# Spreading v over the key rows with DMAs through HBM, an order of its own for the first step, and a re-arranged end

**Profiler page.** How to read it: one execution, slowest core, us unless ns; L and a number is a source line. 1 busy time by engine, 2 the same in 40 slices (tenths; PEclk the granted TensorE clock), 3 DMA queues, 4 the chain that set the end, 5 groups by cost and what they waited for, 6 DMA issues and landing times.

```text
span 566.8 us, 12568 instructions
## 1 busy us (share of the span) xinstructions
PE 550.4 (97%) x4408; PEld 442.3 (78%) x4408; DVE 372.5 (66%) x897; ACT 354.3 (63%) x1090; POOL 209.7 (37%) x239
## 2 busy tenths in 40 slices
PE   8999989999999999999999999999999999999985
PEld 7998868777878778777878779777878777877763
DVE  3556875876768675876768675886768666544552
ACT  1304157874778557874778557874778567856791
POOL 2363462354415362254424362253424252201230
PEclk9999999999999999999999999999999999999998
DMA  6750000000000000000000000000000000000000
GB/s 213 268 235 9 2 2 1 2 20 2 1 2 1 29 0 0 0 28 0 0 0 0 28 0 0 0 27 0 0 0 0 20 0 2 2 10 1 1 11 9
DMA packets 6077, 13.11 MB, mean 23 GB/s; under 512 B 992, under 2 KB 4640, under 8 KB 5280
## 3 DMA queue, kind: packets, MB, share of 16 engines
q1 hardware_dynamic: 6048, 12.72, 6.3%
HBM read 11.67 MB, written 1.05 MB: 22 GB/s over the span
## 4 chain that ended last, share of the span: by engine, by line
PE 91%; DVE 5%; POOL 2%; ACT 1%; issue 1%; POOLq 0%; DVEq 0%; ACTq 0%
PE o_ps L1175 11%; PE qk_ps L1124 10%; PE s_ps L1150 10%; PE t_ps L1163 10%; PE qk_ps L1125 9%; PE scr L1139 9%; PE o_ps L1259 5%; PE scr L999 5%; PE scr L1006 5%; PE scr L1184 4%; PE scr L1074 3%; PE scr L1036 2%; PE scr L1012 1%; PE scr L1081 1%; PE scr L1025 1%; POOL hrstd L443 1%
## 5 line engine op out<-in xcount | busy, mean ns | idle before, releaser
L587 ACT ACTIVATE prob<-s_ps,nmax 128x256 f32<-128x256 f32 x256 | 119.2, 477 | 29.3 <-DVE nmax L851 28.7
L456 POOL TENSOR_TENSOR prob<-prob,rden 128x512 f32<-128x512 f32 x64 | 66.5, 1040 | 133.8 <-DVE rden L859 133.8
L851 DVE TENSOR_REDUCE nmax<-s_ps 128x2 f32<-128x512 f32 x128 | 82.3, 685 | 39.8 <-PE s_ps L1150 39.6
L1124 PE MATMUL qk_ps<-z_sb,wqk_sb 128*128 128x128 f32 x512 | 101.3, 279 | 0.1
L1125 PE MATMUL qk_ps<-u_sb,wqk_sb 128*128 128x128 f32 x512 | 99.0, 275 | 0.0
L1124 PEld LDWEIGHTS qk_ps<-z_sb,wqk_sb 128*128 128x128 f32 x512 | 78.2, 191 | 4.3 <-issue 1.2
L1125 PEld LDWEIGHTS qk_ps<-u_sb,wqk_sb 128*128 128x128 f32 x512 | 77.7, 192 | 0.0
L579 ACT ACTIVATE q_hi<-qk_ps,cst 128x256 fp32r<-128x256 f32 x64 | 30.3, 474 | 73.1 <-PE qk_ps L1125 73.1
L596 ACT ACTIVATE prob<-prob,rden 128x256 f32<-128x256 f32 x128 | 58.8, 517 | 27.3 <-DVE rden L859 26.6
L420 POOL TENSOR_TENSOR chain<-states,kr_sb 128x512 f32<-128x512 f32 x32 | 39.5, 1237 | 96.2 <-DVE states L766 96.2
L1175 PE MATMUL o_ps<-probT,v_sb 128*64 128x256 f32 x512 | 69.4, 392 | 0.0
(11 more groups left out here) (131 smaller groups left out, 1014.4 us busy)
## 6 DMA issues: line engine op xcount, KB each, us to landing
l0w_sb<-in_l0w SPq DMA_DIRECT2D x2, 1024.0 KB, 6.3
wqk_sb<-in_wqkv SPq DMA_DIRECT2D x1, 2048.0 KB, 8.6
wqk_sb<-in_winj SPq DMA_DIRECT2D x1, 2048.0 KB, 12.9
x_sb<-in_x SPq DMA_DIRECT2D x8, 128.0 KB, 2.2
u_in<-in_ctx_in SPq DMA_DIRECT2D x8, 128.0 KB, 2.1
wv_sb<-in_wqkv SPq DMA_DIRECT2D x1, 1024.0 KB, 16.1
wv_sb<-in_winj SPq DMA_DIRECT2D x1, 1024.0 KB, 17.4
out_z<-o_sb SPq DMA_DIRECT2D x8, 128.0 KB, 1.7
```

Of the source, the lines that this page charges most:

```text
L456: pool.tensor_tensor(x, x, r, ALU.mult).then_inc(norm_s[h], 1)
L587: last = act.activation(prob[:, par, h, it, :], s_ps[h][:, it, :], ACT.Exp, bias=nmax[:, par, h, it:it + 1], accum_out=prob_sum[:, par, h, ...
L851: dve.tensor_reduce(nmax[:, p % 2, h, :], s_ps[h][:, :, :], AX.X, ALU.max, negate=True).then_inc(max_s, 1)
L1124: pe.matmul(dst, wqk_sb[:, 0, lt, o], z_sb[:, lt * P:(lt + 1) * P], start=True, stop=False)
```

**Timings so far.**

- time, median of 3: 568.33 us (567.91 to 568.61)
- the profiled execution: 568.49 us, span 566.8 us
- TensorE busy: 550.4 us (97%)
- VectorE, ScalarE, GpSimd busy: 372.5, 354.3, 209.7 us
- share of the ending chain by engine: PE 91%, DVE 5%, POOL 2%, ACT 1%
- turns of the spread v (L1074) in that chain: 3% of the span
- TensorE in the stretch of the first step, 55 to 120 us: 61.47 of 65 us
- the four eight-fold copies of v on ScalarE (L556), one loop step: 2.2 us

**Task.**

```python
def step(s, rkvw):                       # layer 0, for each token
    r_t, k_t, v_t, w_t = rkvw
    a = k_t[:, :, :, None] * v_t[:, :, None, :]      # (head, key row, value row)
    out = jnp.einsum('bhk,bhkd->bhd', r_t, u * a + s)
    return (a + w_t[:, :, :, None] * s, out)
...
score = jnp.einsum('bndi,bndj->bnij', rq, k) * SCALE   # layer 1
prob = jax.nn.softmax(score, axis=-1)
attn_vec = jnp.einsum('bnij,bndj->bndi', prob, v)
attn_out = jnp.einsum('od,bdl->bol', Wo, attn_vec) + bo[None, :, None]
x = attn_out + z1ss
return (x - m) * jax.lax.rsqrt(var + LN_EPS)
```

**Change tried.** v spread over the key rows is made differently from the third batch on (in `first` and `loop`). TensorE turns `v_sb` (two transposes, stage `vT`), ScalarE copies the bank to `vT`, and the DMA queue writes it to HBM and reads it back with a broadcast source into `vspread`, 128x2048 fp32 in two DMAs. VectorE multiplies from `vspread` in stages `kv0` to `kv3`. The prologue keeps the old way. The first step has a SCHEDULE of its own, the places of stages and the SLOTS differ, and the tail does the values of pair 6 before the last turn and reads the turned output from PSUM without a copy.

```diff
-SCHEDULE = {(0, 'start'): ['ln1', 'red', 'xhat'], (0, 'a'): ['yh', 'xT'], (0, 'b'): ["Y'"], (0, 'c'): ['V00', 'mixin'], (1, 'a'): ['mix0', 'hrstd', 'mix1'], (1, 'b'): ['attT'], (1, 'c'): ['V01'], (2, 'a'): ['mix2'], (2, 'b'): ['dec1', "YT'", "yst'"], (3, 'a'): ['wo', 'xhat2'], (3, 'b'): ['dec2', 'kr', 'vg'], (3, 'c'): ['x2T', 'V10'], (4, 'a'): ['V11', 'vr0', 'scan0'], (4, 'b'): ["yn'"], (5, 'a'): ['vr1', 'scan1'], (6, 'a'): ['vr2', 'scan2'], (6, 'b'): ['takex'], (7, 'a'): ['vr3', 'scan3', 'kkrr'], (7, 'b'): ["OT'"], (7, 'c'): ['ffn']}
+SCHEDULE = {(0, 'start'): ['ln1', 'xhat', 'red'], (0, 'a'): ['yh'], (0, 'b'): ['xT'], (0, 'c'): ["Y'", 'V00', 'mixin'], (1, 'a'): ['hrstd', 'mix0', 'mix1'], (1, 'b'): ['V01'], (1, 'c'): ['attT', 'mix2'], (2, 'b'): ['dec1', "YT'", "yst'"], (2, 'c'): ['dec2'], (3, 'a'): ['wo', 'xhat2'], (3, 'b'): ['kr', 'vg', 'vT'], (3, 'c'): ["yn'", 'x2T', 'V10'], (4, 'a'): ['kv0', 'takex', 'scan0', 'kv1'], (4, 'b'): ['V11'], (5, 'a'): ['scan1', 'kv2'], (5, 'b'): ["OT'"], (6, 'a'): ['scan2'], (7, 'a'): ['kv3', 'kkrr'], (7, 'c'): ['ffn', 'scan3']}
+FIRST_SCHEDULE = {(0, 'start'): ['red', 'ln1'], (0, 'a'): ['xhat', 'yh', 'xT'], (0, 'b'): ['V00'], (0, 'c'): ['mixin'], (1, 'a'): ['mix0', 'mix1'], (1, 'b'): ['hrstd', 'V01'], (1, 'c'): ['attT'], (2, 'a'): ['mix2'], (2, 'c'): ['dec1', 'wo'], (3, 'a'): ['xhat2'], (3, 'b'): ['dec2', 'kr', 'vg', 'vT'], (3, 'c'): ['x2T', 'V10'], (4, 'a'): ['kv0', 'kv1', 'scan0'], (4, 'b'): ['V11'], (5, 'a'): ['scan1'], (5, 'b'): ['takex', 'kv2'], (6, 'a'): ['scan2'], (7, 'a'): ['kv3', 'kkrr'], (7, 'c'): ['ffn', 'scan3']}
...
-SLOTS = {'pe': ['scores', 'a', 'project', 'turn', 'b', 'attend', 'c'], 'act': ['exp0', 'qk', 'exp1', 'a', 'b', 'turned', 'norm', 'c', 'attended'], 'dve': ['max0', 'max1', 'a', 'qk', 'b', 'sums', 'turned', 'c'], 'pool': ['a', 'norm', 'c', 'b'], 'pe0': ['attend6', 'turn', 'project', 'start', 'attend7'], 'act0': ['attend6', 'turned', 'qk', 'start', 'attend7'], 'dve0': ['turned', 'start', 'qk']}
+SLOTS = {'pe': ['scores', 'a', 'project', 'b', 'turn', 'attend', 'c'], 'act': ['exp0', 'qk', 'exp1', 'a', 'b', 'turned', 'attended', 'c', 'norm'], 'dve': ['max0', 'max1', 'a', 'qk', 'sums', 'b', 'turned', 'c'], 'pool': ['a', 'norm', 'b', 'c'], 'pe0': ['attend6', 'turn', 'project', 'attend7', 'start'], 'act0': ['turned', 'attend6', 'qk', 'attend7', 'start'], 'dve0': ['turned', 'start', 'qk']}
...
+            def replicate_v(section, b):
+
+                sp.wait_ge(vT_s, b + 1)
+                sp.dma_start(v_rows.rearrange("t h d n -> (h d) t n"), vT[:, :, :]).then_inc(v_out, 16)
+                sp.wait_ge(v_out, 16 * (b + 1))
+                for t in range(ET):
+                    src = v_rows[t].rearrange("h d n -> h (d n)")[:, None, :].to_broadcast([HT, SD, SD * T])
+                    sp.dma_start(vspread[:, t, :, :].rearrange("p d n -> p (d n)"), src).then_inc(vrep_in[t], 16)
...
             for b in each(sp, 1, B - 3):
+                replicate_v("loop", b)
                 store("loop", b - 1)
                 load_u(b + 2)
                 load_x(b + 3)
...
-                act.wait_ge(v_s, c + 1)
-                for n in range(4):
-                    dst, src = spread_v(n)
-                    act.activation(dst, src, ACT.Copy).then_inc(vrep_s, 1)
+                if section in ("pro0", "pro1"):
+                    act.wait_ge(v_s, c + 1)
+                    for n in range(4):
+                        dst, src = spread_v(n)
+                        act.activation(dst, src, ACT.Copy).then_inc(vrep_s, 1)
+
+            def channels_of_v(section, b):
+                bank, ready, _ = use(section, "vT", b)
+                act.wait_ge(scr_ready, ready)
+                if section != "first":
+                    act.wait_ge(v_out, 16 * b)
+                    act.wait_ge(kv_s, 4 * b)
+                act.activation(vT[:, :, :], scr[bank][:, 0:E].rearrange("p (t n) -> p t n", t=ET), ACT.Copy).then_inc(scr_free[bank], 1)
+                act.wait_ge(scr_free[bank], use(section, "vT", b)[2] + 1)
+                act.activation(warm[:, :], carrier[:, 0:1], ACT.Copy).then_inc(vT_s, 1)
...
+            def key_value_rows(b, n):
                 t, dh = n // 2, n % 2
...
+                if dh == 0:
+                    dve.wait_ge(vrep_in[t], 16 * (b + 1))
+                k = kr_sb[:, 0, t:t + 1, :].to_broadcast([P, 4, T])
+                dve.tensor_tensor(kv[:, n, :, :], vspread[:, t, dh * 4:dh * 4 + 4, :], k, ALU.mult).then_inc(kv_s, 1)
...
+                elif name == "vT":
+                    pe.wait_ge(v_s, c + 1)
+                    last = turn(scratch(section, b, name), v_sb)
...
             def tail():
+                attend(False, B - 1, NP - 2)
                 turn_probs(False, B - 1, NP - 1)
-                attend(False, B - 1, NP - 2)
                 output("tail", B, range(NP - 2))
                 attend(False, B - 1, NP - 1)
                 output("tail", B, range(NP - 2, NP))
-                output_to_rows("tail", B)
+                read("tail", B, "Y'")
+                turn(scratch("tail", B, "YT'"), y_sb).then_inc(scr_ready, 1)
                 output_turned("tail", B)
```

More of the change, by code:

```diff
@@ L61 @@
          "scan0", "scan1", "scan2", "scan3", "takex"]
+EARLY = [f"kv{n}" for n in range(4)] + ["vT"]
+FIRST = [f"vr{n}" for n in range(4)]
+LATER_FRONT = [name for name in FRONT if name not in FIRST] + EARLY
 BACK = ["red", "yh", "hrstd", "attT", "wo", "xhat2", "x2T", "kkrr", "ffn"]
@@ L64 @@
 LATE = ["Y'", "YT'", "yst'", "yn'", "OT'"]
-NO_SCRATCH = ["yst'", "yn'", "ln1", "xhat", "scan0", "scan1", "scan2", "scan3", "hrstd", "xhat2", "takex",
+NO_SCRATCH = ["scan0+", "scan1+", "scan2+", "scan3+", "kv0", "kv1", "kv2", "kv3", "yst'", "yn'", "ln1", "xhat", "scan0", "scan1", "scan2", "scan3", "hrstd", "xhat2", "takex",
               "hi0", "hi1", "lo0", "lo1"]
-SCHEDULE = {(0, 'start'): ['ln1', 'red', 'xhat'], (0, 'a'): ['yh', 'xT'], (0, 'b'): ["Y'"], (0, 'c'): ['V00', 'mixin'], (1, 'a'): ['mix0', 'hrstd', 'mix1'], (1, 'b'): ['attT'], (1, 'c'): ['V01'], (2, 'a'): ['mix2'], (2, 'b'): ['dec1', "YT'", "yst'"], (3, 'a'): ['wo', 'xhat2'], (3, 'b'): ['dec2', 'kr', 'vg'], (3, 'c'): ['x2T', 'V10'], (4, 'a'): ['V11', 'vr0', 'scan0'], (4, 'b'): ["yn'"], (5, 'a'): ['vr1', 'scan1'], (6, 'a'): ['vr2', 'scan2'], (6, 'b'): ['takex'], (7, 'a'): ['vr3', 'scan3', 'kkrr'], (7, 'b'): ["OT'"], (7, 'c'): ['ffn']}
+SCHEDULE = {(0, 'start'): ['ln1', 'xhat', 'red'], (0, 'a'): ['yh'], (0, 'b'): ['xT'], (0, 'c'): ["Y'", 'V00', 'mixin'], (1, 'a'): ['hrstd', 'mix0', 'mix1'], (1, 'b'): ['V01'], (1, 'c'): ['attT', 'mix2'], (2, 'b'): ['dec1', "YT'", "yst'"], (2, 'c'): ['dec2'], (3, 'a'): ['wo', 'xhat2'], (3, 'b'): ['kr', 'vg', 'vT'], (3, 'c'): ["yn'", 'x2T', 'V10'], (4, 'a'): ['kv0', 'takex', 'scan0', 'kv1'], (4, 'b'): ['V11'], (5, 'a'): ['scan1', 'kv2'], (5, 'b'): ["OT'"], (6, 'a'): ['scan2'], (7, 'a'): ['kv3', 'kkrr'], (7, 'c'): ['ffn', 'scan3']}
@@ L70 @@
+LEFT = ["vr1+", "vr2+", "vr3+", "scan0+", "scan1+", "scan2+", "scan3+"]
 ORDER = [name for p in range(NP) for phase in ("start", "a", "b", "c")
          for name in SCHEDULE.get((p, phase), [])]
-BEFORE = {'pro0': ['ln1', 'xhat', 'xT', 'mixin', 'mix0', 'mix1', 'mix2', 'takex', 'dec1', 'dec2', 'kr', 'vg', 'vr0', 'scan0', 'vr1', 'vr2', 'scan1', 'vr3', 'scan2', 'scan3'], 'pro1': ['red', 'ln1', 'xhat', 'yh', 'xT', 'mixin', 'mix0', 'hrstd', 'mix1', 'attT', 'mix2', 'dec1', 'wo', 'xhat2', 'dec2', 'kr', 'x2T', 'takex', 'vg', 'vr0', 'scan0', 'vr1', 'scan1', 'kkrr', 'vr2', 'vr3', 'scan2', 'ffn', 'scan3']}
+FIRST_ORDER = [name for p in range(NP) for phase in ("start", "a", "b", "c")
+               for name in FIRST_SCHEDULE.get((p, phase), [])]
@@ L75 @@
+BEFORE = {'pro0': ['ln1', 'xhat', 'xT', 'mixin', 'mix0', 'mix1', 'mix2', 'dec1', 'dec2', 'kr', 'vg', 'takex', 'vr0', 'scan0', 'vr1', 'vr2', 'scan1', 'scan2', 'vr3', 'scan3'], 'pro1': ['red', 'ln1', 'xhat', 'yh', 'xT', 'mixin', 'mix0', 'hrstd', 'mix1', 'attT', 'mix2', 'dec1', 'wo', 'xhat2', 'dec2', 'kr', 'x2T', 'vg', 'takex', 'vr0', 'scan0', 'vr1', 'scan1', 'kkrr', 'vr2', 'scan2', 'vr3', 'ffn', 'scan3']}
 HOLDS = {
-    "pro0": FRONT, "pro1": FRONT + BACK, "first": FRONT + BACK + L1_STAGES,
-    "loop": FRONT + BACK + L1_STAGES + LATE, "pre": BACK + L1_STAGES + LATE, "last": L1_STAGES + LATE, "tail": LATE,
-}
@@ L81 @@
-FILL = {('pro0', 'xT'): 9, ('pro0', 'mixin'): 9, ('pro0', 'dec2'): 1, ('pro0', 'vr2'): 5, ('pro1', 'red'): 17, ('pro1', 'vr0'): 4, ('pro0', 'scan1'): 5, ('pro0', 'vr0'): 8, ('pro1', 'mixin'): 11, ('pro1', 'mix1'): 4, ('pro0', 'mix1'): 5, ('pro1', 'xT'): 11, ('pro1', 'scan3'): 10, ('pro1', 'mix0'): 3, ('pro1', 'scan2'): 2, ('pro0', 'ln1'): 1, ('pro0', 'dec1'): 3, ('pro1', 'attT'): 6, ('pro0', 'scan2'): 5, ('pro1', 'scan0'): 2, ('pro0', 'scan3'): 1, ('pro0', 'vr3'): 5, ('pro1', 'ln1'): 2, ('pro1', 'ffn'): 1, ('pro1', 'vr3'): 1, ('pro1', 'dec1'): 3, ('pro1', 'kkrr'): 1, ('pro1', 'mix2'): 2, ('pro1', 'vr2'): 3}
@@ L82 @@
```

(83 more changed lines are left out.)

**Forecast.** TensorE was taken to bound the loop. Gains of 7 us (spread of v), 1.7 (tail), 1.5 (first step) and 1 (new places in the loop) summed to 11 us, giving 557 us, range 550 to 564.

**Effect.** About level: a run takes 0.28% less time than it did.

| | before | after |
|---|---|---|
| time, median | 568.36 us (10 runs, 567.62 to 568.61) | 567.03 us (10 runs, 565.05 to 567.79) |
| ratio to before | | 0.9972, 95% interval 0.9962 to 0.9982 |
| the profiled execution | 568.49 us, span 566.8 us, mean clock 0.997 | 565.05 us, span 563.3 us, mean clock 0.995 |

The change made the kernel 1.3 us (0.23%) faster, where 11 us were forecast. The profiled execution of after is the quickest of the ten: three of the others took 565.8 to 566.1 us and six 567.0 to 567.8 us, seven of these nine at a mean clock of 0.992 and two at 0.994. The mean clock alone does not put them in order: 565.82 us came with 0.992 and 567.03 us with 0.994. So what the trace shows (3.5 us less) and what the median shows (1.3 us less) have to be told apart.

A forecast was written before the change was run, and what follows sets the result against it.

The forecast's parts named there:

- TensorE's list sets the length of a loop step: Loop: TensorE is busy in all 65 us of a step's stretch, so what leaves its list counts in full, unless a wait replaces it.
- the spread of v: Six steps: removed turns less the new turns and their wait leave 1.2 us a step, 7 us for six.
- four groups of turns are worth 2.0 us: Each of six steps: four groups of four turns leave TensorE, 0.49 us a group, about 2.0 us a step.
- the two new turns of v cost 0.25 us and a wait of 0.6 us: Stage vT: two turns cost 0.25 us, and waiting for ScalarE's copy of v costs about 0.6 us with the hand-overs.
- the data is just in time: Before kv0: spread data arrives 5 to 6 us after vT, needed at about 6 us; perhaps late by a few tenths.
- the way in which the kernel was to become slower: Every step: DMAs land 2 us later, TensorE waits about 2.5 us a step, time 572 us; slower had chance 0.06.
- the new order wins 1 us in the loop and 1.5 us in the first step: New stage places win 1 us in all in the loop; the first step's own order wins 1 to 2 us, summed as 1.5.
- The tail: Tail: pair 6's values move into TensorE's 1.46 us wait for GpSimd and a 0.38 us copy goes, about 1.7 us gained.

**Why the prediction was wrong.**

The prediction gave 557 us, by 11 us of gain: 7 us from the turns in six steps, 1 us from the new places in the loop, 1.5 us from the first step's own order, 1.7 us from the tail, and nothing for the prologue. The time was 567.03 us instead of 568.36 us (ratio 0.9972, interval 0.9962 to 0.9982), outside the range of 550 to 564 us. The direction was right, the size was not.

The premise held that TensorE's list sets the length of a loop step: with the turn, the copy and the DMAs of the new path left out, the changed kernel took 558.74 us, 8.3 us less than with them. What failed are terms of the sum.

**The main cause.** Of the 9.7 us that are missing, about 4.2 are in the spread of v (7 us forecast, 2.8 measured), 3.9 in the new order (2.5 us of gain forecast, 1.4 us of loss measured), and about 2 between the profiled execution and the median, where the changed prologue is the cause that was tested. The largest is the spread. The new path for v takes back about two thirds of what the removed turns give. With the changed order and v spread by the old copies and turns a loop step took 64.10 us; with neither turns nor path 62.48 us; with the path through HBM 63.54 us. So leaving out the turns is worth 1.62 us a step where 2.0 were forecast, and the path costs 1.06 us of it where 0.85 were forecast. In the first step of the profiled execution the path costs 1.66 us, and the turns had cost 1.70 us (62.81 to 61.11 us), so nothing is won there. Over six steps that is 2.8 us won, where 7 us were forecast. The first step varies, though: its write to HBM took 2.60 us in that execution. With the prologue of before put back the write took 1.85 us and the step 62.07 us, so 0.74 us were won in it.

**The step "four groups of turns are worth 2.0 us" was too large.** It took 0.49 us for a group, from the start of four turns to the start of the next matmul. Part of that belongs to the place and not to the turns: the first matmuls behind the scores go slower, and when the turns left, project's first pair there (the matmuls that make q and k of the next heads) grew from 0.39 to 0.49 us by its row. The slot that lost only one group became 0.39 us shorter, and the four groups together gave 1.62 us.

**The step "the two new turns of v cost 0.25 us and a wait of 0.6 us" held.** By the distance of starts TensorE loses 0.64 us between the matmuls that make v and the two turns, and the turns hold it 0.27 us. Without the path the slot is 0.91 us shorter.

**The step "the data is just in time" failed.** It put 5 to 6 us from the turns of v to the data, and measured were 7.5 us until VectorE multiplied the first of it. The largest miss is the reading back: the forecast halved the 6.3 us in which 1 MB had landed, 3.2 us for the first half, but VectorE began on it 4.3 to 4.7 us after the reads were issued. The way from the turns to the issue of the write took 1.2 us, where the forecast had ScalarE's copy of 0.38 us alone. The write took 1.8 us, as forecast. VectorE waits 0.89 us for the data in the step looked at and 1.72 us in the first step. TensorE sees up to 0.35 us of it in a loop step (the slot takes 6.49 to 6.84 us, and 6.49 us without the path) and 0.7 us in the first, as VectorE makes what the next scores need (q_lo and k_lo) only behind its first two products from the spread data. So the way in which the kernel was to become slower (572 us, TensorE waiting 2.5 us a step for late data) did not come about, though the data was late. By the Trainium skill, page "DMA: Bandwidth & Descriptors", section "Anatomy of one DMA", a DMA issued from GpSimd has a fixed cost of about 2 us, most of it the confirmation of the write. The DMAs here are issued from SyncE, and the trace is near that: the write of 128 KB took 1.84 or 1.85 us in four of the six steps, 2.05 and 2.60 us in the others. There are two DMAs in a row on this path.

**The steps "the new order wins 1 us in the loop and 1.5 us in the first step" failed.** With the old turns kept, the changed order made a loop step 0.22 us longer (63.88 to 64.10 us) and the first step 0.31 us longer. The trace puts the 0.22 us at the second stage of the decay (four matmuls), whose move was not tried alone: it went directly ahead of the scores of the next pair and holds TensorE for 0.64 us there, where it took 0.44 us ahead of other matmuls with 128 rows. In the first step the forecast counted on 3.5 us of idle TensorE, but 1.13 of them lay ahead of the first scores, in the prologue. In the step itself two waits of 1.56 and 0.53 us became two of 0.89 and 0.77 us. The forecast had no row that gave the size of this gain; it was put in because the order had changed.

**The forecast had no term for the prologue, and that failed.** The changed prologue has fewer filler matmuls (in the first batch one instead of five before `mix1`, one instead of three before `dec1`). With the prologue of before put back in the changed kernel the time was 565.29 us instead of 567.03 us, and the new prologue alone made the kernel before 1.5 us slower, 569.99 us. Between 10 and 15 us TensorE is busy for 3.47 of 5 us, where it is busy for 4.37 us with the old prologue, and its granted clock then falls to 1.2 GHz. It stays there for 3.4 us in the profiled execution, which is the quickest, and for 6.8 us in executions of three other kernels with the same prologue. In two of them, which are the changed kernel with other places for its stages, the first scores start at 69.56 and 70.28 us instead of 68.41 us. In the third, the kernel before with the new prologue, they start at 70.47 us instead of 68.75 us. By the Trainium skill, page "TensorE: Matmul & The Clock Gate", section "Part 1: The HAM clock gate", activity lifts the clock to 2.4 GHz and idle time lets it fall to 1.2 GHz. The traces agree in the direction, though no single wait of TensorE ahead of the fall was longer than 0.8 us in the profiled execution. Whether the exchanged order of two stages adds to this is not shown, as it was always exchanged together with the fillers.

**The tail held.** The values of pair 6 went into the wait for GpSimd's normalisation, and ScalarE's copy left the chain: from the last scores to the end it took 18.2 instead of 19.6 us, 1.4 us of the forecast 1.7 us.

The sum by the profiled executions: start to the first scores -0.3, first step +0.3, five loop steps -1.7, the step behind them -0.5, the last step +0.2, the rest -1.4, together -3.5 us (span 566.8 to 563.3). The median execution is 2.0 us longer than the profiled one, which leaves the measured 1.3 us. No trace of such an execution was kept. The long low stretch with its later start was worth 1.15 and 1.87 us in the two traces that have it with the changed loop, so it can be most of the 2.0 us. The waits for the spread data also vary, by 0.7 us in the first step between two traces.

It was partly luck that the profiled execution was so quick. In the three traces with the new prologue and the short low stretch the first 20 filler matmuls took 3.90 to 4.05 us, in the three with the long one 4.33 to 4.64 us. Open is what makes that start quick or slow from one execution to the next, and whether it is what decides the length of the low stretch.

**What to carry to other kernels.**

Before a group of instructions is priced by the distance of starts, look at what stands ahead of it and behind it: a cost of the hand-over stays behind for the next one in line. A detour through HBM for data that is needed within a step has a delay of 7.5 us here, so count every hop of it (copy, issue, completion, issue, landing), do not halve the landing time for half of the data, and count the wait at its beginning, where TensorE needs what another engine has yet to copy. Filler matmuls in a prologue are part of the timing: when they are thinned out, compare the granted clock of many executions and not of the profiled one alone.

**What the runs showed of the hardware that was not expected.**

- The first pair of matmuls with 128 rows behind the scores matmuls with 64 rows takes 0.49 us by its row, a pair further on 0.39 us; by the distance of starts 0.32 and 0.22 us. Four matmuls of 128 rows hold TensorE for 0.64 us directly ahead of the scores and for 0.44 us ahead of others with 128 rows.
- The low stretch of 3.4 us in the prologue is hidden in the start of the first scores (68.41 us, and 68.45 us without it), because that execution came to the mixing matmuls at 10.08 instead of 11.00 us. From there on it took 58.33 instead of 57.45 us. With a low stretch of 6.8 us the first scores came at 69.56 and 70.28 us (in the kernel before at 70.47 instead of 68.75 us).
- A write of 128 KB to HBM took 1.84 or 1.85 us in most steps, and 2.60 us in one of the twelve looked at in the changed kernel and the one with the old prologue.
- The clock can fall in the middle of the loop: with the turns of v moved behind the attend and TensorE busy for 9.91 of 12 us, it was 0.52 in the following 3.5 us, and that slot took 1.56 us longer.
